# Expert results added into four DRAM sums in turn instead of two

### What does this kernel compute?

```python
scores = softmax(x @ w_router.T)            # 2048 tokens, 64 experts
topw, topi = top_k(scores, 6)
combine = zeros((T, E)).at[arange(T)[:, None], topi].add(topw)
routed = sum over e of combine[:, e, None] * ((silu(x @ wg[e]) * (x @ wv[e])) @ wo[e])
shared = (silu(x @ swg) * (x @ swv)) @ swo
x = x + layernorm(routed + shared)
```

### Which lines change?

The number of sums becomes four. An addition waits for the landing of the one four before it. Three sums are zeroed ahead of time in place of one. The combining loads four sums per batch; GpSimd adds the third and fourth, VectorE the first and second, then both results.

```diff
--- before.py
+++ after.py
@@ -39,6 +39,7 @@
 WX = KD * 2 * FE + KF * D
 XT = 160
 NW = 8
+NS = 4
 ZW = 1076
 XW = D + 1 + 2 * TOPK
 FF = 1024
@@ -553,10 +554,11 @@
             for i in range(XT * XW // w):
                 sp.dma_start(slots[:, i * w:(i + 1) * w], zeros[:, :]).then_inc(zero_sem, 16)
 
-            flat_ = sum_dram[1].rearrange("(p r) d -> p (r d)", p=P)
-            for lo in range(0, flat_.shape[1], w):
-                hi = min(lo + w, flat_.shape[1])
-                sp.dma_start(flat_[:, lo:hi], zeros[:, 0:hi - lo]).then_inc(zero_sem, 16)
+            for more in sum_dram[1:]:
+                flat_ = more.rearrange("(p r) d -> p (r d)", p=P)
+                for lo in range(0, flat_.shape[1], w):
+                    hi = min(lo + w, flat_.shape[1])
+                    sp.dma_start(flat_[:, lo:hi], zeros[:, 0:hi - lo]).then_inc(zero_sem, 16)
             sp.dma_start(sum_dram[0][T:T + P, :], zeros[:, 0:D]).then_inc(zero_sem, 16)
 
         @block.tensor
@@ -1294,7 +1296,7 @@
         sb, ps, sem = opener(nc, ctx, "ex")
         ld_w = [sem(f"ld_w{i}") for i in range(NW)]
         ld_x = [sem(f"ld_x{i}") for i in range(NB)]
-        added = [sem(f"added{i}") for i in range(2)]
+        added = [sem(f"added{i}") for i in range(NS)]
         y_free, begun, mine_ok, part_ok, score_ok, none_ok, idx_ok = (
             sem(n) for n in ("y_free", "begun", "mine", "part", "score", "none", "idx"))
         xt_ps, xt_ok, gv_ps, sg_ok, h_ok, ht_ps, ht_ok, y_ps, y_ok, pad_ok = (
@@ -1323,18 +1325,18 @@
             pool.memset(h[:, :, FE:KF * P], 0.0).then_inc(pad_ok, 1)
 
             def add(n, k):
-                if not (isinstance(n, int) and n < 2):
-                    pool.wait_ge(added[k % 2], 8 * (n - k % 2))
+                if not (isinstance(n, int) and n < NS):
+                    pool.wait_ge(added[k % NS], 16 // NS * (n - k % NS))
                     pool.sem_inc(y_free, 1)
                 pool.wait_ge(y_ok, n + 3)
                 pool.sem_inc(begun, 1)
-                pool.indirect_dma_start(sum_dram[k % 2], bass.IndirectOffsetOnAxis(idx[k][:, 0:1], 0), y[k][:, :], None,
-                                        compute_op=ALU.add).then_inc(added[k % 2], 16)
+                pool.indirect_dma_start(sum_dram[k % NS], bass.IndirectOffsetOnAxis(idx[k][:, 0:1], 0), y[k][:, :], None,
+                                        compute_op=ALU.add).then_inc(added[k % NS], 16)
 
             pool.wait_ge(zero_sem, 16 * n_zero)
             pipeline(pool, XT, YB, (1, add))
             for done in added:
-                pool.wait_ge(done, 8 * XT)
+                pool.wait_ge(done, 16 // NS * XT)
 
         @block.sync
         def _(sp):
@@ -1461,31 +1463,42 @@
 
     with ExitStack() as ctx:
         sb, ps, sem = opener(nc, ctx, "cb")
-        y_ok, stat, agg = (sem(n) for n in ("y", "stat", "agg"))
-        ld = [[sem(f"ld{i}_{b}") for b in range(B)] for i in range(2)]
-        more = sb("more", [P, NT, D])
+        y_ok, pair, stat, agg = (sem(n) for n in ("y", "pair", "stat", "agg"))
+        ld = [[sem(f"ld{i}_{b}") for b in range(B)] for i in range(NS)]
+        more = [sb(f"more{i}", [P, NT, D]) for i in range(1, NS)]
         stats = sb("stats", [P, NT, 6])
         block = ctx.enter_context(nc.Block())
 
         @block.sync
         def _(sp):
             for b in range(B):
-                for i, dst in enumerate((yout, more)):
+                for i, dst in enumerate((yout, *more)):
                     sp.dma_start(dst[:, b * TB:(b + 1) * TB, :],
                                  sum_dram[i][b * L:(b + 1) * L, :].rearrange("(t p) d -> p t d", p=P)
                                  ).then_inc(ld[i][b], 16)
-            for i in range(2):
+            for i in range(NS):
                 for b in range(B):
                     sp.wait_ge(ld[i][b], 16)
+
+        @block.gpsimd
+        def _(pool):
+            for b in range(B):
+                own = slice(b * TB, (b + 1) * TB)
+                pool.wait_ge(ld[2][b], 16)
+                pool.wait_ge(ld[3][b], 16)
+                pool.tensor_tensor(more[1][:, own, :], more[1][:, own, :], more[2][:, own, :], ALU.add).then_inc(pair, 1)
 
         @block.vector
         def _(dve):
             for b in range(B):
-                for i in range(2):
-                    dve.wait_ge(ld[i][b], 16)
                 own = slice(b * TB, (b + 1) * TB)
-                dve.tensor_tensor(yout[:, own, :], yout[:, own, :], more[:, own, :], ALU.add).then_inc(y_ok, 1)
-                dve.wait_ge(y_ok, b + 1)
+                dve.wait_ge(ld[0][b], 16)
+                dve.wait_ge(ld[1][b], 16)
+                dve.tensor_tensor(yout[:, own, :], yout[:, own, :], more[0][:, own, :], ALU.add).then_inc(y_ok, 1)
+                dve.wait_ge(pair, b + 1)
+                dve.wait_ge(y_ok, 2 * b + 1)
+                dve.tensor_tensor(yout[:, own, :], yout[:, own, :], more[1][:, own, :], ALU.add).then_inc(y_ok, 1)
+                dve.wait_ge(y_ok, 2 * b + 2)
                 for n in range(b * TB, (b + 1) * TB):
                     dve.bn_stats(stats[:, n, :], yout[:, n, :]).then_inc(stat, 1)
             dve.wait_ge(stat, NT)
@@ -2081,7 +2094,7 @@
 
     kvb_dram = nc.dram_tensor("kvb_dram", (T, H, KVW), F32, kind="Internal").ap()
     xs_dram = nc.dram_tensor("xs_dram", (XT * P, XW), F32, kind="Internal").ap()
-    sum_dram = [nc.dram_tensor(f"sum{i}_dram", (T + P, D), F32, kind="Internal").ap() for i in range(2)]
+    sum_dram = [nc.dram_tensor(f"sum{i}_dram", (T + P, D), F32, kind="Internal").ap() for i in range(NS)]
     with ExitStack() as ctx:
         def sb(c, name, shape, dt=F32):
             return c.enter_context(nc.sbuf_tensor(name, shape, dt))
@@ -2091,7 +2104,7 @@
         with ExitStack() as until_dispatch:
             zeros = sb(until_dispatch, "zeros", [P, ZW])
             zero_sem = until_dispatch.enter_context(nc.semaphore("slots_zeroed"))
-            n_zero = XT * XW // ZW + -(-(T // P + 1) * D // ZW) + 1
+            n_zero = XT * XW // ZW + (NS - 1) * -(-(T // P + 1) * D // ZW) + 1
             att = sb(until_dispatch, "att", [P, C, NC_ * G])
             with ExitStack() as delta:
                 mkv = sb(delta, "mkv", [P, NC_, G, C + KVW])
```

### Where does the old version spend its time?

The page is one execution under the profiler, slowest core; times in us unless marked ns, Lnnn a source line. Parts: engine busy times, 40 slices in busy tenths (PEclk is TensorE's granted clock), DMA queues, the critical chain, the costliest instruction groups (busy, mean ns, idle before and its releaser), DMA issues. The chain is left out here.

```text
span 1949.5 us, 52041 instructions
## 1 busy us (share of the span) xinstructions
PE 1468.6 (75%) x16473; PEld 999.9 (51%) x16474; DVE 947.3 (49%) x2823; ACT 669.6 (34%) x1957; POOL 634.0 (33%) x664
## 2 busy tenths in 40 slices
PE   5661137874566398999989809799999999839995
PEld 3351137753322266666667606466665666516663
DVE  3562966567821144444445444344443444346664
ACT  3430014334211133333333313444544454333333
POOL 0000013621277355555556614802103000024443
PEclk9765558986577699999999959899998999969998
DMA  2199920000033388889886530000000000010001
GB/s 70 46 86 52 390 113 1 1 6 2 27 129 126 120 198 203 208 203 211 208 194 109 88 108 1 6 1 1 1 1 3 1 1 1 1 65 0 0 0 43
DMA packets 114521, 147.48 MB, mean 76 GB/s; under 512 B 43008, under 2 KB 94464, under 8 KB 114176
## 3 DMA queue, kind: packets, MB, share of 16 engines
q1 hardware_dynamic: 63600, 89.60, 18.5%
q0 software_dynamic: 27648, 34.21, 10.2%
q10 hardware_dynamic: 23184, 22.57, 4.3%
HBM read 138.87 MB, written 67.24 MB: 106 GB/s over the span
## 5 line engine op out<-in xcount | busy, mean ns | idle before, releaser
L1331 POOL DMA_INDIRECT sum_dram<-ex_y,ex_idx x160 | 249.1, 1557 | 214.2 <-DMA sum_dram<-ex_y,ex_idx 143.1
L1376 PE MATMUL ex_p_gv<-ex_w,ex_xt 128*128 x640 | 223.8, 473 | 23.0 <-ACT ex_xt L1403 11.6
L1718 DVE TENSOR_REDUCE at_nm<-at_p_s 128x1 f32<-128x128 f32 (+3 forms) x256 | 125.5, 491 | 177.6 <-PE at_p_s L1797 171.6
L1763 ACT ACTIVATE at_pr<-at_p_s,at_nm 128x128 f32<-128x128 f32 (+3 forms) x256 | 135.2, 528 | 213.5 <-DVE at_nm L1718 212.7
L1795 PE MATMUL at_p_s<-at_kt,at_qz 128*128 128x256 f32 (+3 forms) x512 | 183.4, 442 | 11.4 <-POOL at_vp L1698 9.7
L1816 PE MATMUL at_p_o<-at_pt,at_vp 128*32 128x128 f32 x1280 | 187.8, 278 | 0.0
L1387 PE MATMUL ex_p_y<-ex_w,ex_ht 128*128 x640 | 165.7, 382 | 0.1
L1816 PEld LDWEIGHTS at_p_o<-at_pt,at_vp 128*32 128x32 f32 x1280 | 119.3, 109 | 81.3 <-issue 81.3
L1376 PEld LDWEIGHTS ex_p_gv<-ex_w,ex_xt 128*128 128x128 f32 x640 | 109.8, 191 | 71.8 <-issue 38.0
L1387 PEld LDWEIGHTS ex_p_y<-ex_w,ex_ht 128*128 128x128 f32 x640 | 118.9, 190 | 46.1 <-issue 12.9
L1805 PE MATMUL at_p_t<-cst,at_pr 128*128 128x128 f32 x640 | 126.5, 296 | 0.8 <-ACT at_pr L1763 0.8
(11 more groups left out here) (255 smaller groups left out, 2832.7 us busy)
## 6 DMA issues: line engine op xcount, KB each, us to landing
ex_w<-in_w_x SPq DMA_DIRECT2D x160, 608.0 KB
xs_dram<-zeros SPq DMA_DIRECT2D x40, 538.0 KB, 7.6
ex_xs<-xs_dram ACTq DMA_DIRECT2D x160, 134.5 KB
kvb_dram<-kvb SPq DMA_DIRECT2D x4, 1088.0 KB
mkv<-kvb_dram SPq DMA_DIRECT2D x64, 68.0 KB
sum_dram<-ex_y,ex_idx POOLq DMA_INDIRECT x160, 4.3
sum_dram<-zeros SPq DMA_DIRECT2D x4, 538.0 KB, 9.0
x_res<-in_x SPq DMA_DIRECT2D x4, 512.0 KB, 6.9
```

The costliest lines, as they stand in the source:

```text
L1331: pool.indirect_dma_start(sum_dram[k % 2], bass.IndirectOffsetOnAxis(idx[k][:, 0:1], 0), y[k][:, :], None, compute_op=ALU.add).then_inc(ad ...
L1376: last = pe.matmul(p_gv[k % 2][:, 0:2 * FE], xt[:, k % 2, c, :], w_[:, ds(w, 1), c * 2 * FE:(c + 1) * 2 * FE].rearrange("p o f -> p (o f)" ...
L1718: dve.tensor_reduce(nm[:, i % SB, :], p_s[i % SB][:, 0:nk * P], AX.X, ALU.max, negate=True).then_inc(max_ok, 1)
L1763: act.activation(pr[:, i % PB, 0:nk * P], p_s[i % SB][:, 0:nk * P], ACT.Exp, bias=nm[:, i % SB, :], accum_out=se[:, j % 2, i % H:i % H + 1 ...
```

### What were the times without the change?

| what | value |
|---|---|
| time, median of 3 runs | 1948.14 us (1941.48 to 1952.88) |
| profiled execution, span | 1949.5 us |
| PE busy | 1468.6 us (75%) |
| DVE busy | 947.3 us (49%) |
| POOL busy | 634.0 us (33%) |
| additions to the sums (L1331), 160 | 249.1 us busy, 1557 ns each; 214.2 us idle before them |
| an addition, issue to landing | 4.3 us median |

### Faster or slower?

The kernel now needs 0.64% more time.

The changed kernel takes 1960.36 us (1958.12 to 1961.74), the kernel before 1947.99 us on the same chip: a ratio of 1.0064, 95% interval 1.0043 to 1.0085. It is slower by 12.4 us, and just outside the predicted range of 1920 to 1960 us.

A forecast was written before the change was run, and what follows sets the result against it. The prediction took waiting for additions to land as bounding the experts, with TensorE and DMA engines next. From 1948.1 us it took 27 us gained and added 16 us for the combining: 1937 us, between 1920 and 1960 us.

The forecast's parts named there:

- the additions as the pace of the experts: Experts: tiles follow the additions, each waiting for the landing two before; GpSimd waited 103.7 us, VectorE 100.5 us for it.
- TensorE's 2.5 us a tile: Experts: TensorE, 97.43 of 100 us busy in the last stretch, sets the floor; reaching it would gain 32 us.
- the DMA engines at a share of 0.97: Experts, 720 to 1000 us: DMA engines, at 0.87 to 0.90, reach only about 0.97, so 2.77 becomes about 2.56 us a tile.
- 27 us: Experts: gain counted from four sums, with the DMA engines limiting the tiles to about 2.56 us each.
- full DMA engines: Experts, rival: DMA engines, not landings, set 2.77 us a tile; gain shrinks to 5 us, 1959 us; slower overall given 0.21.
- the combining at 16 us: End: four batches with doubled loads add 13 us, GpSimd's own addition of 1,024 columns about 2.9 us; together 16 us more.
- the additional zeroing at nothing: Zeroing two more sums happens long before anyone waits for it, so it costs nothing.

### Why was the prediction wrong?

The main cause: four sums make the end 14.7 us longer, and in the experts they lift one of three limits that lie at nearly the same height. With the longer combining and zeroing alone the kernel took 1963.06 us against 1947.45 us before, and with the additions over four sums alone 1946.24 us, a ratio of 0.9998 (0.9978 to 1.0019). All of the loss is the end, and next to nothing came back. The other two limits are how early a tile's rows are fetched, and the loop in which SyncE issues the weights. With four sums, fetching the rows earlier alone gave a ratio to the kernel before of 1.0009 in place of 1.0064, shortening SyncE's loop alone 0.9992, and both together 0.9825.

- *The prediction read the additions as the pace of the experts, because GpSimd waited 103.7 us for landings and VectorE 100.5 us behind it.* As a limit this is real. With two sums and the rows fetched four tiles ahead in place of two the kernel became 0.36% slower. In its traced execution, 7.5 us longer than the median, GpSimd waited 134.4 us of 350 us for landings, and TensorE waited for products that VectorE delivered late. But it was not the only one. After the change the wait for landings is 0.8 us, and between 690 and 1040 us there were only 125 additions in place of 122, 2.80 in place of 2.87 us a tile.
- *It took TensorE's 2.5 us a tile, and the DMA engines at a share of 0.97, for the next limits, and counted 27 us.* This is the step that failed. The traces before and after give 8.8 us, of which 6.3 us is a shorter tail after the last result that the prediction had not counted, and the kernel with the additions over four sums alone gained at most 4.3 us. TensorE's 2.5 us held, 2.48 us where nothing else limited; the share of 0.97 is an assumption that no run shows, the highest in these stretches being 0.96. Two limits lay between. The fetch of a tile's rows started two tiles ahead and often landed just before its use or late: 18.8 us of TensorE's stalls between 690 and 1040 us stand at 19 such tiles. And SyncE, which issues the weights, ran its loop of register loads without a pause: 2.75 us a pass, 1.3 us of waiting in 350 us. Even with each expert's fetch skipped after the first, SyncE's full loop held four sums at 2.57 us a tile, with 0.6 us of waiting. Lifting either limit alone left the other: with four sums, rows four tiles ahead gave 2.73 us a tile (in an execution 6.1 us under the median), SyncE's loop shorter by one load 2.71 us. Lifting both gave 2.48 us, TensorE busy for the whole stretch, and 1911.93 us in spite of the longer end.
- *It named full DMA engines as the strongest way to the slower side, with 1959 us.* The time came out there by luck, as the mechanism did not. A share of 0.86 to 0.89 at about 205 GB/s looked nearly full, but the kernel with both limits lifted ran at 0.96 and 234 GB/s without TensorE waiting. One thing is left open: that kernel fetches the same expert's weights each time, and whether other experts' would come as fast was not separated from it. Its weights' packets took less of the DMA engines' time, 30.6% for 21.79 MB between 800 and 1000 us against 35.3% for 22.30 MB after the change; with two sums and the same fetches they did not, 36.3% for 22.05 MB.
- *It priced the combining at 16 us.* This held: 14.7 us by the trace, 5.6 us until the first batch is joined and 9.1 us more from there to the last, where the loads are twice as many. GpSimd's addition of 1,024 columns took 2.33 us where 2.9 us was estimated from 256 columns.
- *It put the additional zeroing at nothing.* No wait shows it; first results came at 666.0 to 679.5 us in the traces, without an order by the amount of zeroing.

SyncE's loop could be seen in the trace before the change. Its waits between 690 and 1040 us, all of them:

```profile
SPq L1349 <- PE ex_p_y L1387: 4.3, 7, 1.6
```

In the other 345.7 us it went through 126 passes, 2.74 us each, so with this loop as it is the tiles could come down from 2.87 to about 2.74 us (an estimate), not to 2.56 us.

The Trainium skill, Perfetto Trace Analysis, section "Identifying the Most-Contended Engine", says that matmul busy time is a poor measure of how near TensorE is to its peak, and that the occupancy of 16 DMA engines misleads. The traces agree with both. After the change TensorE's busy share was 94% (330.07 of 350 us) at 2.80 us a tile, which looks like 6% to gain; with both limits lifted it was 100% at 2.48 us, 11% less. The DMA share in the stretch from 800 to 900 us went from 0.87 to 0.96 meanwhile.

The traces before and after differ by 8.7 us over the whole span (1958.2 - 1949.5), the times by 12.4 us with an interval of 8.4 to 16.6 us. The end and the experts make 5.9 us of the 8.7 us (14.7 - 8.8), and the first result comes 3.0 us later. Behind the combining 2.1 us are made up before the attention's first maximum and 1.7 us lost after it. What is missing to 12.4 us comes from which execution was traced: that of the kernel before spans 1949.5 us, and its median execution about 1946.2 us, an estimate from the 1.8 us by which the listed times exceed their spans. Why the first result comes earlier in one execution than in another stays open.

### What carries over to other kernels?

A long wait that ends last shows a limit, but what a change there is worth is set by the next limit, so each engine that supplies the stage should be asked for its own time per tile before a gain is counted: the loop of the queue that issues its loads too, and the lead of every fetch against its landing. A queue that stands in no busy row, as SyncE's does here, can be the one that hardly ever waits; its row in the waits, 4.3 us in 350 us before the change and 1.3 us after it, gives it away. A fixed cost at the end, as the loads of two more sums here, was paid in full, and was well priced from the rows.

### What did the runs show of the hardware?

- Issuing a weight fetch is cheap, 0.08 to 0.40 us, but the three register loads with their checks and address arithmetic around it made a pass of 2.75 us on SyncE. A register load took 0.27 us in the median and up to 0.71 us. The Trainium skill, DMA: Bandwidth & Descriptors, section "Latency and other measured facts", gives a floor of about 600 ns for such a load; the single instructions here are shorter, and the measurement decides.
- The Trainium skill, Perfetto Trace Analysis, section "What "DMA-bound" means", names the issuing engine's sequencer as one thing that can bind. The trace agrees on the place: SyncE waited 1.3 us of 350 us. What filled it were register instructions rather than the issues, which took 0.095 us of a pass in the median.
- With the weights fetched once only, the additions landed in 3.8 us in the median, with two sums as with four, in place of 4.2 us after the change and 4.3 us before it. Four sums and two then ran the experts in 406.2 and 408.6 us.
